# Attention with exact shifts: plain scores 24 units ahead instead of 32, one transfer for the shift, and preparing work at other steps

## The edit

The plain scores run one and a half groups ahead instead of two: `plain_beside` gives the unit that goes beside a turned one. The maxima of the next group are turned, scaled and stored at step 4 of a group instead of step 0, in one transfer over 16 partitions and four rows instead of four transfers. In groups 0 and 2 they share step 4 with the output. The preparing work of a batch moves from (1, 4), (2, 4), (3, 0), (3, 4) to (1, 6), (2, 6), (3, 1), (3, 6), given as (group, step).

```diff
+    LATE = 8
...
-        EXTRA = {(0, 6): "vt", (1, 4): "xa", (2, 4): "q", (3, 0): "k", (3, 4): "v"}
+        EXTRA = {(0, 6): "vt", (1, 6): "xa", (2, 6): "q", (3, 1): "k", (3, 6): "v"}
...
-                    if k == 9 and g % 2 == 0 and not at_start(b, g):
+                    if k == 1 and g % 2 == 0 and not at_start(b, g):
                         uses.append(("out", g, 0))
...
+        def plain_beside(b, g, k):
+            if k >= LATE:
+                return b, g, k - LATE
+            return (b, g - 1, k + LATE) if g else (b - 1, GROUPS - 1, k + LATE)
...
             def load_shift(g, par, freed):
                 sp.wait_ge(s_freed, freed)
-                for j in range(GROUP):
-                    row = j * ROWS + SHIFT_SLOT
-                    sp.dma_start(q_stack[row:row + 1, g, :].bitcast(F32),
-                                 shift[j * NB:(j + 1) * NB, par, :].bitcast(F32)).then_inc(shift_loaded, 16)
+                sp.dma_start(q_stack[SHIFT_SLOT:P:ROWS, g, :].bitcast(F32),
+                             shift[:, par, :].bitcast(F32)).then_inc(shift_loaded, 16)
...
-                for k in range(UNITS):
+                for k in range(UNITS if G == 0 else UNITS - LATE):
                     scores(use, use % SLOTS_S, G, k)
...
-                    kind = {(1, 4): "xa", (1, 9): "q", (1, 12): "k", (1, 15): "v"}.get((G, k))
+                    kind = {(0, 8): "xa", (1, 3): "q", (1, 5): "k", (1, 7): "v"}.get((G, k))
...
-                    pe.wait_ge(shift_loaded, G * (16 * GROUP) + 16 * GROUP)
-                    if ahead(b, g):
-                        pe.wait_ge(stacks_loaded[g2], (b + (1 + (g + 2) // GROUPS)) * 32)
+                    pe.wait_ge(shift_loaded, G * 16 + 16)
                     for s in range(STEPS):
                         scores_turned(b, g, 2 * s)
                         scores_turned(b, g, 2 * s + 1)
-                        if ahead(b, g):
-                            for k in (2 * s, 2 * s + 1):
-                                scores(*s_use(b, par, "unit", g, k), g2, k)
+                        if 2 * s == LATE and ahead(b, g):
+                            pe.wait_ge(stacks_loaded[g2], (b + (1 + (g + 2) // GROUPS)) * 32)
+                        for k in (2 * s, 2 * s + 1):
+                            b1, g1, k1 = plain_beside(b, g, k)
+                            if fixed(b1) and b1 < 0:
+                                scores(LEAD_S - UNITS + k1, (LEAD_S - UNITS + k1) % SLOTS_S, 1, k1)
+                            elif ahead(b1, g1):
+                                p1 = par if g or k >= LATE else 1 - par
+                                scores(*s_use(b1, p1, "unit", g1, k1), (g1 + 2) % GROUPS, k1)
...
-                        if s == 0 and not at_end(b, g):
+                        if 2 * s == LATE and not at_end(b, g):
                             use, at = s_use(b, par, "max", g)
                             turn_maxima(use, at, (g + 1) % 2, use - 2 if ahead(b, g) else use)
...
-                        if k == 9 and g == 2:
+                        if k == 1 and g == 2:
                             finish_output(*s_use(b, par, "out", g), b, 0, par)
-                        if k == 9 and g == 0 and not at_start(b):
+                        if k == 1 and g == 0 and not at_start(b):
                             finish_output(*s_use(b, par, "out", g), b - 1, 2, 1 - par)
```

## What the kernel has to compute

```python
q = (xn @ Wq + bq).reshape(B, T, H, D // H)      # B=16, T=512, D=128, H=16
k = (xn @ Wk + bk).reshape(B, T, H, D // H)
v = (xn @ Wv + bv).reshape(B, T, H, D // H)
attn = jnp.einsum('bnhd,bmhd->bnmh', q, k) * scale
w = jax.nn.softmax(attn, axis=2)
y = jnp.einsum('bnmh,bmhd->bnhd', w, v).reshape(B, T, D)
...
x = x + attention(xn, ...) + mixture_of_experts(xn, ...)
```

## Baseline

| | |
|---|---|
| median of 3 runs | 1188.74 us (1187.47 to 1188.92) |
| the profiled execution, its span | 1185.78 us, 1183.9 us |
| PE, DVE, ACT, POOL busy in the span | 1091.3, 999.5, 874.6, 585.3 us |
| maxima, L687, DVE | x1024, 632.9 us, mean 678 ns |
| probs, L647, ACT | x1024, 543.5 us, mean 598 ns |
| turned scores, L504, PE | x1024, 308.5 us, mean 498 ns |
| plain scores, L495, PE | x1024, 294.2 us, mean 504 ns |
| values, L517, PE | x4096, 322.3 us, mean 387 ns |
| issue to landing, q_stack from q_terms, 256 KB | 4.1 us |
| issue to landing, router bias from memory, 4 KB | 2.4 us |

### Profiler output for the unedited kernel

One profiled execution on the slowest core, in us unless ns is written; L12 is line 12 of the kernel. 1 busy time (PEld: TensorE's weight loads), 2 busy tenths in 40 slices (PEclk: granted clock), 3 DMA queues, 4 the chain that ended last, 5 costly groups with the idle time before them and its releaser, 6 DMA issues.

```text
span 1183.9 us, 28269 instructions
## 1 busy us (share of the span) xinstructions
PE 1091.3 (92%) x8392; PEld 608.8 (51%) x8392; DVE 999.5 (84%) x1931; ACT 874.6 (74%) x1629; POOL 585.3 (49%) x573
## 2 busy tenths in 40 slices
PE   4489999499999967999999999999999999999997
PEld 2267788378888843333444444444444444444332
DVE  6779976378888866899999999999999999999992
ACT  4355666377777741888888888888888888888886
POOL 0477777333333322274474474474474474474732
PEclk9589999799999985899999999999999999999999
DMA  7033453456666623232332332332332332332420
GB/s 236 32 116 130 163 183 110 133 161 185 183 178 184 186 69 71 47 73 64 83 74 60 84 72 58 85 72 58 85 71 58 85 70 59 86 67 63 106 49 26
DMA packets 111244, 117.67 MB, mean 99 GB/s; under 512 B 11600, under 2 KB 77520, under 8 KB 111184
## 3 DMA queue, kind: packets, MB, share of 16 engines
q1 hardware_dynamic: 102992, 100.14, 33.1%
q0 software_dynamic: 8192, 16.79, 4.7%
HBM read 47.68 MB, written 30.93 MB: 66 GB/s over the span
## 4 chain that ended last, share of the span: by engine, by line
PE 51%; DVE 4%; issue 3%; ACT 3%; POOL 2%; DMA 1%; POOLq 0%; SPq 0%; ACTq 0%; DVEq 0%
PE ps_out L517 20%; PE ps_t L504 20%; PE ps_s L495 4%; DVE maxima L687 3%; PE ps_t L468 1%; ACT probs L647 1%; PE ps_s L468 1%; PE ps_t L486 1%; PE ps_s L526 1%; PE ps_t L487 1%; PE ps_t L488 1%; ACT oT L628 1%; POOL routed L367 1%; DMA q_stack<-q_terms 0%; POOL xaT_lo L398 0%
## 5 line engine op out<-in xcount | busy, mean ns | idle before, releaser
L687 DVE TENSOR_REDUCE maxima<-ps_s 128x1 f32<-128x512 f32 x1024 | 632.9, 678 | 49.7 <-PE ps_s L495 43.9
L647 ACT ACTIVATE probs<-ps_t 128x512 f32<-128x512 f32 x1024 | 543.5, 598 | 62.3 <-PE ps_t L504 58.4
L517 PE MATMUL ps_out<-probs,v_one 128*18 128x256 f32 x4096 | 322.3, 387 | 10.9 <-ACT oT L628 6.6
L504 PE MATMUL ps_t<-q_stack,k_stack 32*128 32x512 f32 x1024 | 308.5, 498 | 0.9 <-ACT probs L647 0.9
L495 PE MATMUL ps_s<-k_stack,q_stack 32*128 32x512 f32 x1024 | 294.2, 504 | 6.9 <-DMA q_stack<-q_terms 5.6
L504 PEld LDWEIGHTS ps_t<-q_stack,k_stack 32*128 32x128 f32 x1024 | 132.5, 182 | 203.5 <-ACT probs L647 83.9
L1142 POOL DMA_INDIRECT slots_dram<-xn,slot_in x128 | 133.4, 1043 | 83.5 <-issue 41.2
L517 PEld LDWEIGHTS ps_out<-probs,v_one 128*18 128x18 f32 x4096 | 69.2, 96 | 138.7 <-ACT probs L647 84.2
L367 POOL DMA_INDIRECT routed<-routed_dram,slot_tile x128 | 122.1, 954 | 37.0 <-issue 35.3
L495 PEld LDWEIGHTS ps_s<-k_stack,q_stack 32*128 32x128 f32 x1024 | 128.8, 185 | 16.2 <-DVE maxima L687 8.0
L1480 POOL TENSOR_TENSOR t_w<-t_w_raw,t_w 128x768 fp32r<-128x768 f32 x39 | 72.2, 1853 | 128.0 <-ACT t_w L1576 128.0
(11 more groups left out here) (177 smaller groups left out, 1624.2 us busy)
## 6 DMA issues: line engine op xcount, KB each, us to landing
k_stack<-k_terms SPq DMA_DIRECT2D x64, 256.0 KB, 3.7
q_stack<-q_terms SPq DMA_DIRECT2D x64, 256.0 KB, 4.1
t_w_raw<-experts_dram SPq DMA_DIRECT2D x39, 384.0 KB, 3.3
t_xt<-slots_dram SPq DMA_DIRECT2D x39, 256.0 KB, 3.7
routed_dram<-t_y_out SPq DMA_DIRECT2D x39, 256.0 KB, 3.3
xn<-x_dram SPq DMA_DIRECT2D x16, 256.0 KB, 5.3
s_xt<-xnT SPq DMA_DIRECT2D x16, 256.0 KB
s_res<-x_dram SPq DMA_DIRECT2D x16, 256.0 KB
```

The costliest lines, as they stand in the source:

```text
L504: pe.matmul(ps_t[:, t_bank(b, off), :], k_stack[rows, g, m * P:(m + 1) * P], q_stack[rows, g, :], start=True, stop=True, tile_position=(j ...
L517: mm = pe.matmul(ps_out[j * ROWS:j * ROWS + 2 * PAIR_ROWS, cols], v_one[:, par, m, g * GROUP + j, c0:c0 + 2 * PAIR_ROWS], probs[:, m, j, c ...
L647: act.activation(probs[:, m, j, :], ps_t[:, t_bank(b, off), :], ACT.Exp).then_inc(t_freed, 1)
L687: dve.tensor_reduce(maxima[:, par, j * NB + n:j * NB + n + 1], ps_s[:, at, :], AX_X, ALU.max).then_inc(s_freed, 1)
```

## Timing with the edit

The kernel needs nearly the same time, 0.36% less.

| | before | after |
|---|---|---|
| median (7 runs each) | 1188.27 us (1187.47 to 1190.29) | 1184.37 us (1182.16 to 1185.86) |
| ratio | | 0.9964, 95% interval 0.9953 to 0.9976 |
| the profiled execution, its span | 1185.78, 1183.9 us | 1185.86, 1183.3 us |
| first plain score to first turned score | 22.05 us | 18.39 us |
| first plain score to first read of the output | 49.62 us | 45.22 us |

What follows compares the result with a forecast made beforehand. The prediction took VectorE to bound the steady batches. From 1188.7 us it took 7 for steady batches and 3 for the lead and added 0.4 for the tail: about 1179 us, between 1171 and 1187.

Steps and rivals of the forecast that it cites:

- the lead: Before the first turned score: eight fewer reductions, worth 4.8 us, counted as 3 us saved because VectorE also waits there.
- The steady part: Steady attention batches of 44.50 us: new placement saves 0.5 us per batch, 7 us over 14 batches.
- VectorE is the limit: Steady batch: VectorE, busy 41.60 of 44.50 us, sets the pace; its gaps of 2.5 us are what placement can win.
- Two steps behind the output hides the gaps of q and vt: Steady batch: q and vt two steps behind finish_output (1.34 us on VectorE) should hide gaps of 0.31 and 0.2 us.
- The tail: End of the kernel: the eight reductions come back, four steps at about 1.2 us against 1.1, costing 0.4 us.
- The transfer: One-transfer shift: frees SyncE, off the path; about 4.5 us available, about 1 us to turn and scale, 2.4 us landing.
- a late shift: Group starts: landing of 5 us or more could add 16 us, giving 1195 us; chance of slower 0.09.

Runs made afterwards that it cites:

- run 24: No run label: part of "plain scores run 24 units ahead", the distance in the changed kernel (median 1184.37 us).

## Looking back

### Why the forecast had the sign right and the size wrong

**The main cause.** The 3.9 us come from the lead. With eight plain scores fewer ahead of the first turned one, that one comes 3.66 us sooner after the first plain score (18.39 against 22.05 us), and the first read of the output 4.40 us sooner (45.22 against 49.62 us). In all six kernels whose plain scores run 24 units ahead the first of these stretches is 18.1 to 18.4 us. With only four fewer, in a kernel of its own, the read comes 2.46 us sooner, though that kernel's median was only 0.6 us below that of the kernel before beside it (1186.64 against 1187.21 us). The steady part, 11 batches of it measured, gives nothing: 44.57 us a batch before, 44.55 after. The forecast took 7 of its 10 us from the steady part and 3 from the lead, so its sign came true through the smaller of its two gains.

**"VectorE is the limit" was the step that failed.** The forecast read VectorE as the engine that sets a steady batch, because it shows idle time only after TensorE's preparing matmuls, 2.5 of 44.5 us, and booked 7 us for hiding some of it. With half of the reduction left out in two of 16 units, 2.1 us of VectorE's work per batch, a batch still took 44.53 us, and VectorE's idle time over ten batches rose from 24.2 to 43.6 us. With 1.7 us taken off ScalarE's exponentials a batch fell to 43.97 us, with 1.8 us taken off TensorE's values to 43.63, and VectorE's idle time over the same 445 us fell with them, to 21.0 and 16.1 us. So TensorE and ScalarE hold each other up. The way they do it is read from the program and not tested by itself: TensorE issues turned scores, plain scores, values and preparing work in one order, and each turned score needs one of three banks back from ScalarE, which must also empty the prepared ones. VectorE's gaps follow from the pace of the two others and do not set it. Which of their waits costs most in a step, and what share is neither's, these runs leave open.

The Trainium skill, "Perfetto Trace Analysis", section "Identifying the Most-Contended Engine", takes for VectorE, ScalarE and GpSimd the share of busy time, and names the highest one the engine to work on. Here that is VectorE by 41.6 of 44.5 us, and taking 2.1 us off it moved nothing; the measurement decides. The same section calls the busy share of matmuls a poor measure of how close a kernel is to its limit, and with that the trace agrees: over the 445 us from 665 to 1110 us TensorE was busy for 438.4 to 439.2 us with each of the three cuts (438.4 without), also where it was TensorE's own work that was cut.

**"Two steps behind the output hides the gaps of q and vt" failed too.** q's gap rose from 0.31 to 0.44 us. A likely reason, not tested by itself: what VectorE has left to do while TensorE prepares is what stands in the four slots at that moment, and at its old place the output was among them. The forecast also had VectorE work for 1.34 us on an output; its rows have 0.36 us for the reciprocal and 0.49 for the two multiplications together, 0.85 in all. And vt was not moved: in both kernels it stands at step 6 of the first group, two steps behind the output. Its gap did vanish and v's fell by 0.19, but not through the new steps: with the old steps put back alone vt shows no gap either, v 0.57 us and q 0.28. That kernel took 1182.76 us (1181.83 to 1183.61) against 1184.37 (1182.16 to 1185.86), a batch 44.46 against 44.55: the new steps are worth nothing. (The kernel before was at 1187.21 us beside the first and at 1188.27 beside the second.)

**The lead was sized too low.** 3 us were booked for eight reductions that last 4.8, since VectorE also waits there for the preparing matmuls. It gave 3.66 by the first turned score, and 4.40 by the first read of the output in this pair; with the old steps put back it was 3.66 and 3.05.

**The tail was booked at 0.4 us, and single traces are too coarse to size it.** In the profiled pair the last four half batches took 2.83 us longer. With the old steps put back, which leaves the tail's order as it is, they took 0.67 longer than before. A lead of 3.66 to 4.40 us less 0.4 to 0.7 is 3.0 to 4.0, and the medians differ by 3.9. Most of the 2.83 belongs to that one execution. TensorE stood still there for 0.96 us:

```profile
1096.11 0.49 PE L499 MATMUL ps_s<-k_stack,q_stack 32*128 32x512 f32 x1
1097.57 0.49 PE L499 MATMUL ps_s<-k_stack,q_stack 32*128 32x512 f32 x1 [0.96 <-DVE maxima L695]
```

The view names VectorE, but VectorE reduced without a pause up to 1097.78 us and then ran dry itself:

```profile
1092.20 5.58 DVE L695 TENSOR_REDUCE maxima<-ps_s 128x1 f32<-128x512 f32 x9 [0.59 <-PE ps_s L499]
1098.09 0.69 DVE L695 TENSOR_REDUCE maxima<-ps_s 128x1 f32<-128x512 f32 x1 [0.31 <-PE ps_s L499]
```

At one reduction every 0.60 us it was done by about 1096.0 us with the slot that TensorE needed next, the one of four scores before. What TensorE waited for is not shown. About 1.1 us after TensorE went on, its granted clock fell from 2.4 to 1.2 GHz, from about 1098.7 to 1102.1 us, where the profiled execution of the kernel before stayed at 2.4 GHz. By an estimate, 3.4 us at half the clock cost at most 1.7 us, so this and the 0.96 us come to at most 2.7 of the 2.83.

**The transfer was judged rightly for the changed kernel and too lightly in itself.** The forecast called SyncE off the path and gave the shift 4.5 us, of which it would need about 3.4. No start of a group waits for it, indeed. But the one transfer is what allows the maxima to be turned at step 4: with four transfers again the kernel took 1201.07 us, 13.9 more than the kernel before beside it (1187.21), with TensorE waiting up to 1.2 us for the shift. The lever that the forecast named for a slower kernel, a late shift, was the right one, and its price in that kernel was 0.9 us a batch. The transfer's own way, from its issue to the turned score that waited for it, came out at 1.7 to 2.4 us, median 2.0, where the forecast took 2.4 for a landing. The Trainium skill, "DMA: Bandwidth & Descriptors", section "Anatomy of one DMA — SWDGE (gpsimd) path", gives a fixed cost of about 2.0 us for a transfer that GpSimd issues; this one is issued by SyncE, so its 2.0 us stand beside that figure and are no test of it.

### What to carry to other kernels

An engine that idles only after another's extra work is not thereby the limit: leave a little of its work out and see whether the period moves, before a gain is booked on its gaps. A lead that fills a pipeline before its second half starts is paid once, so shorten it as far as the slowest round trip allows, and expect at the end of the kernel no more than the first mark behind the lead shows; when a step of that round trip moves closer to its use, count the issue time of each transfer with the landing. In a periodic kernel compare marks that recur every period: they split a difference of 4 us into lead, steady part and tail, where the medians alone can't.

### What the runs showed of the hardware

- Two microseconds of work can vanish into idle time without a trace in the period, on an engine that is busy for 93% of it (VectorE, 41.6 of 44.5 us).
- Behind the loop, where the last two batches stand written out, single executions have stalls without a releaser that explains them, such as VectorE's 2.35 us between two instructions that need nothing from elsewhere, or TensorE's 0.96 us for a slot that had been read. Their cause wasn't tried.
- In three of the eight traces the granted clock of TensorE fell from 2.4 to 1.2 GHz between the loop and the last read of the output, 1 to 2 us after TensorE had gone on from a pause or while it still stood: a pause of 0.96 us in the changed kernel (then 3.4 us at 1.2 GHz), of 2.25 us with 28 units ahead (6.8 us), of 0.58 us with the values cut by half in two steps (some 40 us, until about 1175 us, which cost that execution about 13 us: 50.6 us for its last two half batches against 38.0). A pause alone doesn't tell: with four transfers TensorE waited 0.97, 1.16 and 1.17 us in the same part of the kernel, and the clock stayed at 2.4 GHz.
